# An LM tower on one core: GELU outputs rounded by an integer write, and the last product in split float32 from chunk 1 on

## The diff under test

The last multiply-add of the GELU now yields 256 times the value and writes it as int32 (`yq`), which rounds it. The separate rounding on VectorE (`round_hidden`) is gone; ScalarE writes `yq / 256` in its place (`hidden_out`): as float32 into `hq` for chunk 0, rounded to fp32r into `hq_hi` for chunks 1 to 3. For these chunks VectorE subtracts that from `yq / 256` (`hidden_lo`, 128x512), `wf2` is split once into `wf2_hi` (ScalarE) and `wf2_lo` (VectorE), and `ff_out` is three fp32r products for each token tile in place of one float32 product. High and low parts share the room of `hq`, so each has two buffers. The rounding of the final output (`final_round`) is replaced in the same way by an integer write in `final_bias`; the last sum scales it back. The calls of all engines stand in a new order throughout; only the end of two lists is shown.

```diff
@@ -165,12 +167,15 @@
             v.nn = v.sact[:, :, :].rearrange("p m n -> p (m n)")
             v.x_hi, v.x_lo = at("fx_hi" + tag, x_at, FULL, fp32r), at("fx_lo" + tag, x_at + 4096, FULL, fp32r)
             ring, ring_r = at("ring" + tag, ring_at, [P, 14, CH]), at("ring_r" + tag, ring_at, [P, 14, CH], fp32r)
-            ring_i = at("ring_i" + tag, ring_at, [P, 4, CH], i32)
+            ring_i = at("ring_i" + tag, ring_at, [P, 6, CH], i32)
             v.act3, v.act3_hi, v.act3_lo = ring[:, 0:UP, :], ring_r[:, UP:2 * UP, :], ring_r[:, 0:UP, :]
             v.xq, v.seg = ring_i[:, 0:2, :], ring_i[:, 2:4, :]
             v.gl, v.gr, v.dx = (ring[:, 2 * i:2 * i + 2, :] for i in range(2, 5))
             v.hq = ring[:, 10:14, :]
-            v.fin = ring[:, 0:2, :].rearrange("p a n -> p (a n)")
+            v.hq_hi, v.hq_lo = ring_r[:, 10:12, :], ring_r[:, 12:14, :]
+
+            v.yq = ring_i[:, 4:6, :]
+            v.fin = ring_i[:, 0:2, :].rearrange("p a n -> p (a n)")
             return v
 
         def f(n):
...
@@ -182,7 +187,11 @@
                                  side + f(5128), side + f(11280), side + f(6152), side + f(7176), side + f(12304), side + f(8200))
         F_side = feed_views("", side, side + f(1032), side + f(3080))
         F_main = feed_views("_b", main + f(7168), main + f(10248), main)
-        wf2 = at("wf2", side + f(10256), [P, KF, D])
+        wf2_at = side + f(10256)
+        wf2 = at("wf2", wf2_at, [P, KF, D])
+
+        wf2_hi = at("wf2_hi", wexp_at, [P, KF, D], fp32r)
+        wf2_lo = at("wf2_lo", wf2_at, [P, KF, D], fp32r)
         wf1_hi = at("wf1_hi", side + f(12304), [P, KD, FF], fp32r)
 
         pa = [ctx.enter_context(nc.psum_tensor(f"pa{i}", [P, CH], fp32)) for i in range(4)]
...
         fino_ok = sem("fino_ok")
 
         def col(j, n=1):
@@ -356,6 +368,9 @@
         def split_before(c, in_full):
 
             return len([i for i in range(c + 1) if i not in in_full])
+
+
+        OUT_SPLIT = 1
 
         def up_bank(j):
             return 2 * ((j + 1) % 2)
...
@@ -583,7 +598,9 @@
             def gelu_left(c, g):
                 act.wait_ge(seg_ok, KF * c + g + 1)
                 if g >= 2:
-                    act.wait_ge(yq_ok, KF * c + g - 1)
+                    act.wait_ge(hq_ok, KF * c + g - 1)
+                    if c >= OUT_SPLIT:
+                        act.wait_ge(hl_ok, KF * (c - OUT_SPLIT) + g - 1)
                 nc.scalar.activation(F[c].gl[:, g % 2, :], F[c].seg[:, g % 2, :], ACT.Gelu, scale=SEG).then_inc(gelu_ok, 1)
 
             def gelu_right(c, g):
@@ -592,6 +609,23 @@
                     act.wait_ge(dxg_ok, KF * c + g - 1)
                 nc.scalar.activation(F[c].gr[:, g % 2, :], F[c].seg[:, g % 2, :], ACT.Gelu, scale=SEG, bias=col(V_RIGHT)
                                      ).then_inc(gelu_ok, 1)
+
+            def hidden_out(c, g):
+                act.wait_ge(yq_ok, KF * c + g + 1)
+                if c < OUT_SPLIT:
+                    if g >= 4:
+                        act.wait_ge(ff_ps, KF * c + g - 3)
+                    dst = F[c].hq[:, g % 4, :]
+                else:
+                    if g >= 2:
+                        act.wait_ge(ff_ps, KF * c + g - 1)
+                    dst = F[c].hq_hi[:, g % 2, :]
+                nc.scalar.activation(dst, F[c].yq[:, g % 2, :], ACT.Copy, scale=1.0 / 256.0).then_inc(hq_ok, 1)
+
+            def f2_high_part():
+
+                act.wait_ge(corr_ps, 2 * NC)
+                high_part(wf2_hi, wf2, ld_f2, f2_hi_ok)
 
             def high_part(hi, raw, loaded, done):
                 act.wait_ge(loaded, 16)
...
@@ -1242,19 +1309,25 @@
             def rise_by_distance(c, g):
                 dve.wait_ge(dg_ok, KF * c + g + 1)
                 dve.wait_ge(dx_ok, KF * c + g + 1)
-                nc.vector.tensor_tensor(F[c].dx[:, g % 2, :], F[c].dx[:, g % 2, :], F[c].gr[:, g % 2, :], ALU.mult).then_inc(dxg_ok, 1)
+                nc.vector.scalar_tensor_tensor(F[c].dx[:, g % 2, :], F[c].dx[:, g % 2, :], -1.0 / SEG, F[c].gr[:, g % 2, :],
+                                               ALU.mult, ALU.mult).then_inc(dxg_ok, 1)
 
             def interpolate(c, g):
                 dve.wait_ge(dxg_ok, KF * c + g + 1)
-                nc.vector.scalar_tensor_tensor(F[c].dx[:, g % 2, :], F[c].dx[:, g % 2, :], -1.0 / (256.0 * SEG), F[c].gl[:, g % 2, :],
+
+                nc.vector.scalar_tensor_tensor(F[c].yq[:, g % 2, :], F[c].gl[:, g % 2, :], 256.0, F[c].dx[:, g % 2, :],
                                                ALU.mult, ALU.add).then_inc(yq_ok, 1)
 
-            def round_hidden(c, g):
-                dve.wait_ge(yq_ok, KF * c + g + 1)
-                if g >= 4:
-                    dve.wait_ge(ff_ps, KF * c + g - 3)
-                nc.vector.tensor_scalar(F[c].hq[:, g % 4, :], F[c].dx[:, g % 2, :], ROUND_256, ROUND_256, ALU.add, ALU.subtract
-                                        ).then_inc(hq_ok, 1)
+            def hidden_lo(c, g):
+                dve.wait_ge(hq_ok, KF * c + g + 1)
+                if g >= 2:
+                    dve.wait_ge(ff_ps, KF * c + g - 1)
+                nc.vector.scalar_tensor_tensor(F[c].hq_lo[:, g % 2, :], F[c].yq[:, g % 2, :], 1.0 / 256.0, as32(F[c].hq_hi[:, g % 2, :]),
+                                               ALU.mult, ALU.subtract).then_inc(hl_ok, 1)
+
+            def f2_low_part():
+                dve.wait_ge(ff_ps, KF * OUT_SPLIT)
+                low_part(wf2_lo, wf2, wf2_hi, f2_hi_ok, f2_lo_ok)
 
             def final_bias(c, i):
                 fin = F[c].fin
@@ -1263,21 +1336,20 @@
                     dve.wait_ge(out_ps, c + 1)
                 else:
                     dve.wait_ge(ff_ps, KF * c + KF)
-                nc.vector.tensor_tensor(fin[:, cut].rearrange("p (t n) -> p t n", n=D), FPS[c][i][:, :].rearrange("p (t n) -> p t n", n=D),
-                                        b2_sb[:, :].unsqueeze(1).broadcast_to([P, 2, D]), ALU.add).then_inc(fin_ok, 1)
-
-            def final_round(c, i):
-                fin = F[c].fin
+
+                nc.vector.scalar_tensor_tensor(fin[:, cut].rearrange("p (t n) -> p t n", n=D),
+                                               FPS[c][i][:, :].rearrange("p (t n) -> p t n", n=D), 256.0,
+                                               b2_256[:, :].unsqueeze(1).broadcast_to([P, 2, D]), ALU.mult, ALU.add).then_inc(fin_ok, 1)
+
+            def final_sum(c, i):
                 cut = slice(2 * i * D, 2 * (i + 1) * D)
                 dve.wait_ge(fin_ok, 2 * c + i + 1)
-                nc.vector.tensor_scalar(fin[:, cut], fin[:, cut], ROUND_256, ROUND_256, ALU.add, ALU.subtract
-                                        ).then_inc(finq_ok, 1)
-
-            def final_sum(c, i):
-                fin = F[c].fin
-                cut = slice(2 * i * D, 2 * (i + 1) * D)
-                dve.wait_ge(finq_ok, 2 * c + i + 1)
-                nc.vector.tensor_tensor(H[c][:, cut], fin[:, cut], H[c][:, cut], ALU.add).then_inc(fino_ok, 1)
+                nc.vector.scalar_tensor_tensor(H[c][:, cut], F[c].fin[:, cut], 1.0 / 256.0, H[c][:, cut], ALU.mult, ALU.add
+                                               ).then_inc(fino_ok, 1)
+
+            def bias_256():
+                dve.wait_ge(ld_b2, 16)
+                nc.vector.tensor_scalar(b2_256[:, :], b2_sb[:, :], 256.0, None, ALU.mult).then_inc(b2s_ok, 1)
 
             def low_part(lo, raw, hi, rounded, done):
                 dve.wait_ge(rounded, 1)
...
+            hidden_lo(3, 3)
             final_bias(2, 0)
-            final_bias(2, 1)
-            interpolate(3, 3)
             gelu_rise(3, 4)
-            round_hidden(3, 3)
             rise_by_distance(3, 4)
-            distance(3, 5)
+            gelu_rise(3, 5)
             interpolate(3, 4)
-            gelu_rise(3, 5)
-            round_hidden(3, 4)
             rise_by_distance(3, 5)
             distance(3, 6)
+            interpolate(3, 5)
+            hidden_lo(3, 4)
+            final_sum(2, 0)
+            hidden_lo(3, 5)
+            distance(3, 7)
             gelu_rise(3, 6)
-            interpolate(3, 5)
             rise_by_distance(3, 6)
-            round_hidden(3, 5)
+            gelu_rise(3, 7)
             interpolate(3, 6)
-            distance(3, 7)
-            gelu_rise(3, 7)
-            round_hidden(3, 6)
             rise_by_distance(3, 7)
-            final_round(2, 0)
+            hidden_lo(3, 6)
             interpolate(3, 7)
-            round_hidden(3, 7)
-            final_sum(2, 0)
-            final_round(2, 1)
+            final_bias(2, 1)
+            hidden_lo(3, 7)
             final_sum(2, 1)
             final_bias(3, 0)
-            final_round(3, 0)
...
             def ff_out(c, g):
                 pe.wait_ge(hq_ok, KF * c + g + 1)
+                parts = ((F[c].hq[:, g % 4, :], wf2),)
+                if c >= OUT_SPLIT:
+                    if c == OUT_SPLIT and g == 0:
+                        pe.wait_ge(f2_lo_ok, 1)
```

(289 more changed lines are left out.)

623 lines of the change are left out of this document (293 added, 330 removed).

## The program it belongs to

```python
base = emb_table[token_ids]                       # 2 x 1024 tokens, width 256
out = base + 0.1 * sum_d (base @ W_exp[d].T @ W_proj[d].T) * (domain == d)
x = attention_layer(out)                          # linear attention, local conv, gated mix
x = x + (silu(h2 @ w1.T) * (h2 @ w2.T)) @ w3.T    # inner width 704
# last stage, on n = layernorm(x):
def float2fix(x, bits):  return round(x * 2**bits) / 2**bits
hid = n @ w1 + b1                                 # 256 -> 1024
xq  = float2fix(hid, 8)
y   = interp(xq, 33 points of the exact GELU on [-4, 4])   # piecewise linear
y   = float2fix(y, 8)
out = x + float2fix(y @ w2 + b2, 8)               # 1024 -> 256
```

## The kernel as it stood

| | |
|---|---|
| time, median of 3 | 388.55 us (388.24 to 389.44) |
| the profiled execution's own time | 389.54 us |
| its span | 387.7 us |
| TensorE (PE) busy | 367.8 us, 95% |
| VectorE (DVE) busy | 330.9 us, 85% |
| ScalarE (ACT) busy | 211.1 us, 54% |
| GpSimd (POOL) busy | 35.5 us, 9% |
| PE start, end of its last instruction group | first at 9.66 us; last busy slice ends at about 382 us |
| granted TensorE clock | 0.996 of full speed |
| one ACT copy of a 128x512 tile (`act3_hi`, 318 to 388 us) | 617 ns |
| one DVE low part of `wup`, 128x2816 | 3.1 us |

### Its profile

How to read it: one execution, slowest core, us unless ns; L and a number is a source line. 1 busy time by engine, 2 the same in 40 slices (tenths; PEclk the granted TensorE clock), 3 DMA queues, 4 the chain that set the end, 5 groups by cost and what they waited for, 6 DMA issues and landing times.

```text
span 387.7 us, 4998 instructions
## 1 busy us (share of the span) xinstructions
PE 367.8 (95%) x1744; PEld 278.0 (72%) x1744; DVE 330.9 (85%) x627; ACT 211.1 (54%) x342; POOL 35.5 (9%) x35
## 2 busy tenths in 40 slices
PE   0989999999999999999999999999999999999994
PEld 0556454555688978658888988875789988987883
DVE  0169999999999999999769999999765756999997
ACT  3203665473526299584243489845144159859850
POOL 5210600000120040001002010001001100010000
PEclk9999999999999999999999999999999999999998
DMA  4590200030000020000010000000000000000002
GB/s 121 184 423 21 55 0 0 2 109 1 2 0 0 2 54 3 0 1 2 0 56 1 0 2 0 2 2 0 20 35 0 2 0 2 1 2 1 0 2 109
DMA packets 4393, 11.77 MB, mean 30 GB/s; under 512 B 1040, under 2 KB 1424, under 8 KB 3984
## 3 DMA queue, kind: packets, MB, share of 16 engines
q1 hardware_dynamic: 3600, 9.34, 6.3%
q0 software_dynamic: 768, 2.11, 2.0%
HBM read 9.35 MB, written 2.10 MB: 30 GB/s over the span
## 4 chain that ended last, share of the span: by engine, by line
PE 71%; issue 12%; DVE 11%; POOL 2%; ACT 2%; DMA 1%; POOLq 0%; DVEq 0%; ACTq 0%
PE pf L1880 17%; PE pa L1873 10%; PE pf L2077 7%; PE pa L1880 7%; PE pf L1873 5%; PE pa L1992 5%; PE pf L2057 4%; PE pa L2077 3%; PE pa L1923 2%; PE pf L1992 2%; PE pa L1886 2%; PE pa L1965 1%; PE pf L2006 1%; PE pf L1886 1%; DVE conv L1046 1%
## 5 line engine op out<-in xcount | busy, mean ns | idle before, releaser
L2077 PE MATMUL pf<-wf,ring 128*128 128x256 f32 x192 | 43.8, 379 | 0.0
L2077 PEld LDWEIGHTS pf<-wf,ring 128*128 128x128 f32 x192 | 36.1, 190 | 5.5 <-issue 0.5
L556 ACT ACTIVATE sact<-pf 128x512 f32<-128x512 f32 (+1 forms) x18 | 10.8, 598 | 28.9 <-PE pf L1880 28.7
L2057 PE MATMUL pf<-w_hi,ring_r 128*128 128x256 f32 x132 | 24.5, 282 | 0.0
L580 ACT ACTIVATE ring_i<-pf,b 128x512 int32<-128x512 f32 x24 | 16.3, 685 | 10.9 <-PE pf L1880 4.8
L2057 PE MATMUL pf<-w_lo,ring_r 128*128 128x256 f32 x72 | 20.5, 289 | 1.0 <-DVE ring_r L1194 1.0
L1880 PE MATMUL pf<-fx_hi,wup_lo 128*128 128x512 f32 x66 | 21.2, 402 | 0.0
L2057 PEld LDWEIGHTS pf<-w_hi,ring_r 128*128 128x128 f32 x132 | 20.7, 189 | 0.0
L1880 PE MATMUL pf<-fx_hi,wup_hi 128*128 128x512 f32 x66 | 20.7, 394 | 0.0
L1880 PE MATMUL pf<-fx_lo,wup_hi 128*128 128x512 f32 x66 | 20.7, 394 | 0.0
L413 POOL TENSOR_TENSOR msz<-msz,vecs 128x4 f32<-128x4 f32 x4 | 5.6, 1404 | 157.1 <-ACT msz L539 157.1
(11 more groups left out here) (299 smaller groups left out, 966.3 us busy)
## 6 DMA issues: line engine op xcount, KB each, us to landing
out<-resid SPq DMA_DIRECT2D x8, 256.0 KB, 2.0
wup_lo_raw<-w_up SPq DMA_DIRECT2D x1, 1408.0 KB, 8.1
wf_lo_raw<-w_f SPq DMA_DIRECT2D x1, 1024.0 KB, 11.6
wf<-w_f SPq DMA_DIRECT2D x1, 1024.0 KB, 4.7
wqkv_lo_raw<-w_qkv SPq DMA_DIRECT2D x1, 768.0 KB, 4.1
w_lo_raw<-w SPq DMA_DIRECT2D x1, 768.0 KB, 9.6
wmix<-w_mix SPq DMA_DIRECT2D x1, 512.0 KB, 5.2
wexp_lo_raw<-w_exp SPq DMA_DIRECT2D x1, 256.0 KB, 3.0
```

Source lines behind the costliest of these rows:

```text
L2057: mm = nc.tensor.matmul(ps[:, c0:c0 + D], x[:, j, cols], w[:, j, :], start=False, stop=(j == UP - 1 and p == 1), skip_group_check=True)
L2077: mm = nc.tensor.matmul(FPS[c][t // 2][:, (t % 2) * D:(t % 2 + 1) * D], F[c].hq[:, g % 4, t * P:(t + 1) * P], wf2[:, g, :], start=(g == 0 ...
```

## Expected

TensorE was taken to bound most of the kernel, with VectorE and ScalarE near full in the last 45 us. About 2.5 + 0.7 us sure, some 1 us of chunk 2, less up to 1 us: near 3.5 us, so 385.0 us (380.8 to 390.5).

## Measured

New time over old: 1.0119, so slower.

The changed kernel takes 393.49 us (392.78 to 394.08) against 388.50 us: 1.0119 times the time before, 95% interval 1.0103 to 1.0135. It is slower by 5.0 us between the two medians, 4.6 us by the ratio. TensorE has less to do, and the time did not follow it.

A forecast was written before the change was run, and what follows sets the result against it.

The forecast's parts named there:

- A group's product falls from 1.73 to 1.4 us: TensorE's wf2 product for a group of eight: 1.73 us in plain float32, 1.4 us as twelve split products.
- VectorE pays 0.26 us more for each group in chunks 1 to 3: VectorE: a 0.60 us subtraction replaces a 0.34 us rounding; splitting wf2 costs about 2.2 us once.
- the limit only changes its engine: Last stages of the last two chunks: next to nothing gained, as VectorE and ScalarE need about what TensorE needed, 3.1 us.
- Chunk 1's 2.5 us: TensorE's saving in chunk 1, claimed to reach the end time in full because VectorE has slack there: 2.5 us.
- Some 1 us of chunk 2's saving: Part of TensorE's 2.5 us saving in chunk 2, ahead of VectorE's full stretch, claimed to reach the end: some 1 us.
- The tail loses its final roundings, 0.7 us: After the last product: the final roundings go, claimed to take a sure 0.7 us off the time.
- The strongest other side: From about 330 us: full VectorE takes 3.6 us more, and shallow buffers cause waits; about 391 us; slower at all 0.23.
- Its other half: Same case: two buffers in place of four make ScalarE and VectorE wait for each other at every group; no separate size.

## Review

### Why the prediction was wrong

The prediction was 385.0 us, range 380.8 to 390.5; the kernel takes 393.49 us, where it took 388.50 us before.

**Main cause.** In chunks 2 and 3 the split puts a VectorE subtraction of 0.60 us (the low part of the GELU output) where a rounding of 0.34 us stood, in a stretch in which VectorE hardly rests: before, it was busy 39.8 of the last 40.3 us. From the first product of chunk 3's `up` to the end the kernel takes 83.5 us against 79.8, though TensorE has less to do and idles for 7.0 us of it against 0.3. VectorE's busy time in that part rose by 2.65 us (16 low parts in place of 16 roundings, +4.3; four final roundings gone, -1.7), its idle time by 1.0: together the 3.7 us lost. Two runs show that the low parts of chunks 2 and 3 are what costs. With the low parts of these two chunks half as wide, and nothing else changed but the columns that the product reads, the kernel took 390.81 us, 2.7 us less. With the split kept in chunk 1 and taken out of chunks 2 and 3, in the same order of calls, it took 388.88 us, 4.6 us less, and as long as before the change. A quarter of the width gave 390.77 us, no more than half; what limits there was not found.

All these runs have the new order of calls, and its part in the end is not separated. With the old operations, roundings included, put in the new order that same part took 84.6 us, longer still, though VectorE had its old work: TensorE idled 3.0 us more than before and its last 16 records took 2.0 us more at a lower granted clock. Without split and roundings, with ScalarE's pass, it took 79.5 us in this order. So what is shown is that in the new order VectorE's steps there lengthen the end; that the longer step costs as much in the old order is not shown, as no run had the new operations in it.

**Second cause.** The part ahead of that point gained 0.4 us only. Without any split, but in the new order and with ScalarE's pass, it took 2.2 us longer than before (207.2 against 205.0 us); with the split it took 204.6 us, so the split of chunk 1 gave 2.6 us, and the rest of the change took 2.2 us back. With the old operations put in the new order it took 208.7 us, so the order alone is able to cost that much. What of the 2.2 us is order and what the integer rounding on ScalarE was not separated. TensorE's calls there are the same set. Without the split it idled 1.6 us over them, against 1.3 us before, so hardly any of the 2.2 us is a wait that shows as idle time; where it arises stays open.

Step by step:

- *A group's product falls from 1.73 to 1.4 us.* Right: twelve products took 1.42 us.
- *VectorE pays 0.26 us more for each group in chunks 1 to 3, and 2.2 us for the low part of wf2.* Right: 0.60 against 0.34 us, and 2.3 us. The Trainium skill, "VectorE: DVE Perf Modes", section "The perf-mode tier table", gives an fp32 `tensor_scalar` in SBUF a faster mode than an fp32 `tensor_tensor`. The trace agrees: the rounding, a `tensor_scalar`, took 418 ns, and a `tensor_tensor` of the same size 686 ns. The subtraction is a `scalar_tensor_tensor` with two tensor inputs and took 689 ns.
- *In the end part the limit only changes its engine, since a group needs 3.0 us of VectorE and 3.1 of ScalarE where TensorE needed 3.1.* This is the step that failed: the last stages were to gain next to nothing, and they lost 3.7 us. It compared a group's own steps and left out what VectorE does between them in the same stretch: chunk 3's residuals, statistics, normalisation and its split, chunk 2's final sums. The five steps of 16 groups are 48 of the 72.3 us for which VectorE is busy in the end part; the other 24 us stood in no term. VectorE was full beside TensorE before the change, at 10.00 of 10 us busy from 350 to 360 us, and the prediction had read this itself. With all that it does counted, VectorE had no room for 0.26 us more in each group.
- *Chunk 1's 2.5 us come through, "sure".* The split gave them, 2.6 us, but the new order was priced at nothing, and the rest of the change, the order and the integer rounding on ScalarE, took 2.2 us.
- *Some 1 us of chunk 2's saving comes through.* It did not: all products of chunk 2 with `wf2` lie in the end part, which became longer.
- *The tail loses its final roundings, 0.7 us.* Half right: from the start of the last interpolation to the start of the last sum it was 5.7 us before, with the rounding of the last group in it, and 5.3 us after, with a pass through ScalarE and a low part in that place. 0.4 us are left of the 0.7.
- *The strongest other side: 14 groups at 0.26 us in VectorE's full stretch, about 391 us.* This is what the runs point to. Its 3.6 us lie close to the 3.7 us measured, in part by luck: the end has 16 groups, so 4.3 us, four final roundings fewer give back 1.7 us, and 1.0 us of idle time came on top. Its other half, two buffers that make ScalarE and VectorE wait for each other at every group, is shown by no run. To be slower at all was given a chance of 0.23, against a gain in front that mostly did not come, 0.4 us in place of 2.5.

ScalarE's extra pass and the two buffers in place of four, a possible cause ahead of the runs, did not lengthen the end where VectorE had less to do: without the split, with the pass and with four buffers, it took 79.5 us; with the pass, two buffers and quarter-width low parts also 79.5 us.

### What to carry to other kernels

Before work is moved off the limiting engine, look for the second engine that is full in the same stretch: there a step's price can reach the end time, however small it is beside the saving. Here a low part of half the width, about 4 us less for VectorE in all, gave back 2.7 us. Count all that the engine does in that stretch, not the steps of one group. A new order of calls is a change of its own with a price of its own, and is best run alone, in both directions: the old operations in the new order, and the new ones in the old. Cut both traces at a piece of work before which the same calls stand, and measure the parts. Where a split pays in one stage and costs in another, it can be taken in the first alone, but the sum has to be made: here it only came out even.

### What the runs showed of the hardware

TensorE's clock fell late in the changed kernel. It idled for 2.54 us from 374.5 us on, and soon after it ran at 0.50 of full speed, the lower of its two levels, 1.2 GHz; timeline of TensorE, and the stretch with its granted clock in the third column from the end:

```profile
377.06 0.55 PE L2143 MATMUL pa<-wf_lo,ring_r_b 128*128 128x256 f32 x1 [2.54 <-ACT ring_r_b L623]
377.41 0.64 PE L2143 MATMUL pa<-wf_hi,ring_r_b 128*128 128x256 f32 x2
377.84 0.42 PE L2143 MATMUL pa<-wf_lo,ring_r_b 128*128 128x256 f32 x1
378.05 0.63 PE L2143 MATMUL pa<-wf_hi,ring_r_b 128*128 128x256 f32 x2
378.48 0.42 PE L2143 MATMUL pa<-wf_lo,ring_r_b 128*128 128x256 f32 x1
...
378.00:380.00 2.00, 2.00 (x12) 2.00 (x11) 1.97 (x5) 1.48 (x3) 0.00 (x0) 0.50 0.34 131
```

The three products of a token tile took 0.64 us from start to start (377.84 to 378.48 us), against 0.35 us at full clock. It cost the changed kernel nothing that the trace shows, since the products of the group after next waited for VectorE again, for 1.26 us. The granted clock did differ between executions of one kernel: with half-width low parts three executions had a mean granted clock of 0.998 and spans of 387.2 to 388.6 us, five had 0.993 and 388.9 to 390.5 us. The profiled one was of the first kind. That is a likely reason for medians that gained less than the profiled end parts, not a tested one. The Trainium skill, "TensorE: Matmul & The Clock Gate", section "What's actually happening", describes a gate with these two levels, set by how busy the engine has been, whose moment of change varies with its phase; the traces agree on the levels and on the order of events, and the spread between executions fits.

An integer write cost VectorE nothing: interpolations to int32 took 686 ns, to float32 684 ns. ScalarE's copy from int32 to fp32r took 0.63 us, like its other copies.
